# Reordering the last token steps on all five engines of an audio tower kernel

## The edit

In step 11 DVE handles the norm of tile 11 by itself and then tile 9's; POOL takes the roots of tile 11 (h) and of tile 10 (attention) before that of tile 9 and before weighing tile 8. The attention root of tile 11 stays at the head of step 13, while the weighing of tile 9 moves from step 12 to step 13. ACT does the norm of tile 9 in step 12 behind the norm and copy of tile 11, and in the later steps takes xfT before the exponential. DVE places the slots of tile 9 in step 13, behind h of tile 11, and mixes the slots of tile 10 with the ranks of tile 11 in step 14. PE transposes tile 10 before the positions of tile 9 and computes the last logits in step 13.

```diff
@@ -594,24 +594,42 @@
                 stand(pool)
                 pool.tensor_scalar(xf[t.slot(2)][0:R, D:ROW], wsel[0:R, 0:E], wfac[0:R, :], SCALE, ALU.mult, ALU.mult).then_inc(wts_ready, 1)

+            def rstd_a(t):
+                rstd(t, a_links, sq_done, mean_sq, 1.1920928955078125e-07, ve_a, rs_a, rs_a_ready)
+
+            def rstd_o(t):
+                rstd(t, o_links, var_o_ready, mv_o[:, 1:2], 1e-5, ve_o, rs_o[t.slot(2)], rs_o_ready, mv_o[:, 0:1], nm_o, xf_ready)
+
+            def rstd_h(t):
+                rstd(t, h_links, var_h_ready, mv_h[:, 1:2], 1e-5, ve_h, rs_h, rs_h_ready, mv_h[:, 0:1], nm_h, hx_ready, rs1_h)
+
             def rstd_x(t):
                 rstd(t, x_links, var_x_ready, mv_x[:, 1:2], 1e-6, ve_x, rs_x, rs_x_ready, mv_x[:, 0:1], nm_x, x_normed)

             def step(s):
-                rstd(s + -2, a_links, sq_done, mean_sq, 1.1920928955078125e-07, ve_a, rs_a, rs_a_ready)
+                if not final(s + -1):
+                    rstd_a(s + -2)
                 rstd_x(s + 2)
+                move_numbers(s + -4)
                 if not draining(s):
-                    move_numbers(s + -4)
                     invert_weights(s + -3)
+                if s.off == TILES + 1 and draining(s):
+                    invert_weights(s + -4)
+                    weigh_rows(s + -4)
                 rstd(s, t_links, var_t_ready, mv_t[:, 1:2], 1e-6, ve_t, rs_t, rs_t_ready)
                 if has(s + -2):
                     wait(pool, exp_done, (s + -2).n - 1)
-                rstd(s + -2, o_links, var_o_ready, mv_o[:, 1:2], 1e-5, ve_o, rs_o[s.slot(2)], rs_o_ready, mv_o[:, 0:1], nm_o, xf_ready)
-                if not draining(s):
+                if final(s):
+                    rstd_h(s)
+                    rstd_a(s + -1)
+                    rstd_o(s + -2)
                     weigh_rows(s + -3)
-                rstd(s, h_links, var_h_ready, mv_h[:, 1:2], 1e-5, ve_h, rs_h, rs_h_ready, mv_h[:, 0:1], nm_h, hx_ready, rs1_h)
-                if draining(s):
-                    move_numbers(s + -4)
+                else:
+                    rstd_o(s + -2)
+                    if not draining(s):
+                        weigh_rows(s + -3)
+                    rstd_h(s)
+                if draining(s) and s.off > TILES:
                     invert_weights(s + -3)
                     weigh_rows(s + -3)

@@ -784,22 +802,22 @@

             def drain(s):

-                if s.off == TILES:
-                    square(s + -2)
-                if s.off == TILES + 1:
-                    number_tokens(s + -4)
                 norm_h(s + -1)
                 copy_T(s + -1, xn_transposed, p_xnT, xnT, attn_done, xnT_copied)
-                exp(s + -3)
-                add_hx(s + -1)
-                if s.off != TILES + 1:
+                if s.off == TILES:
+                    norm_o(s + -3)
+                    exp(s + -3)
+                    add_hx(s + -1)
                     number_tokens(s + -4)
+                    square(s + -1)
+                copy_T(s + -2, xf_transposed, p_xfT, xfT, logits_done, xfT_copied)
                 if s.off == TILES:
                     norm_o(s + -2)
-                    square(s + -1)
-                copy_T(s + -2, xf_transposed, p_xfT, xfT, logits_done, xfT_copied)
-                if s.off != TILES:
-                    norm_o(s + -2)
+                else:
+                    exp(s + -3)
+                    if s.off == TILES + 2:
+                        norm_o(s + -3)
+                    number_tokens(s + -4)

             def number_tokens(t):

@@ -832,11 +850,14 @@
                     norm_x(s + 2)
                     copy_xT(s + 1)
                 add_hx(s + -1)
+                if final(s):
+                    square(s + -1)
                 copy_T(s + -2, xf_transposed, p_xfT, xfT, logits_done, xfT_copied)
                 if isinstance(s.i, int) and s.off == 2:
                     act_e.wait_ge(w_clsT_done, 1)
                     act_e.copy(w_clsT[:, :, :], p_logits[:, 0:KD * NE2].rearrange("p (k n) -> p k n", k=KD)).then_inc(w_clsT_copied, 1)
-                norm_o(s + -2)
+                if not final(s):
+                    norm_o(s + -2)

             def angles():

@@ -1163,10 +1184,8 @@
                 def hot_high(self):
                     self.hot(hot_hi, iota_hi1, hi1, [R, GROUPS, HI, EG]).then_inc(hot_ready, 1)

-            def place_slots(slots, read=True):
-
-                if read:
-                    slots.read()
+            def place_slots(slots):
+
                 slots.high()
                 slots.low()
                 slots.hot_low()
@@ -1182,29 +1201,61 @@

             def drain(s, norm_o, route, slots):

-                if norm_o:
+                if s.off == TILES:
+                    route.maximum()
                     norm_o.scale()
+                    route.scale_maximum()
                     norm_o.add()
-                if s.off <= TILES + 1:
-                    route.maximum()
-                    route.scale_maximum()
+                    low_xn(s + -1)
                     norm_o.stats()
                     norm_o.aggregate()
                     rank(route)
-                low_xn(s + -1)
-                if s.off == TILES:
                     route.weights()
-                    place_slots(slots)
+                    slots.read()
                 if s.off == TILES + 1:
+                    norm_o.scale()
+                    norm_o.add()
+                    norm_o.stats()
+                    route.maximum()
+                    norm_o.aggregate()
+                    route.scale_maximum()
+                    place_slots(Slots(s + -4))
+                    rank(route)
                     route.weights()
                     slots.read()
                 if s.off == TILES + 2:
                     route.maximum()
                     route.scale_maximum()
-                    place_slots(Slots(s + -4), False)
-                    rank(route)
+                    before_last = Slots(s + -4)
+                    before_last.high()
+                    before_last.low()
+                    before_last.hot_low()
+                    route.invert()
+                    route.bias()
+                    before_last.hot_high()
+                    route.best()
+                    route.strike()
+                    route.choose()
                     route.weights()
+                    slots.read()
                     place_slots(slots)
+
+            def last_step(s, norm_h, norm_o, slots):
+
+                norm_h.stats()
+                norm_h.aggregate()
+                low_xn(s + -1)
+                norm_h.centre()
+                norm_h.scale()
+                norm_h.stats_of_h()
+                slots.read()
+                norm_h.aggregate_h()
+                norm_o.stats()
+                slots.high()
+                norm_o.aggregate()
+                slots.low()
+                slots.hot_low()
+                slots.hot_high()

             def step(s):

@@ -1235,6 +1286,9 @@
                     route.strike()
                     route.choose()
                     route.weights()
+                if final(s):
+                    last_step(s, norm_h, norm_o, slots)
+                    return
                 if norm_h:
                     norm_h.stats()
                 if norm_o:
@@ -1591,7 +1645,8 @@
                     pe.wait_ge(w_clsT_copied, 1)
                 if has(s + -4) and not final(s + -3):
                     pe.wait_ge(pos_read, (s + -4).n + 1)
-                logits(s + -3)
+                if s.off != TILES + 2 or not draining(s):
+                    logits(s + -3)
                 embed(s, KX, 3 * KX)
                 add_bias(s)
                 if isinstance(s.i, int) and s.off == 1:
@@ -1600,17 +1655,20 @@
                 transpose_x(s + 1)
                 if draining(s):
                     mix(s + -1)
+                    transpose_d(s + -2, h2_ready, h2, p_xfT, (xfT_copied,), xf_transposed)
                     if s.off == TILES:
                         positions(s + -3)
                         table(s + -4)
-                    transpose_d(s + -2, h2_ready, h2, p_xfT, (xfT_copied,), xf_transposed)
-                    if s.off > TILES:
-                        if s.off == TILES + 2:
-                            positions(s + -4)
+                    if s.off == TILES + 1:
+                        logits(s + -2)
                         table(s + -4)
-                        if s.off == TILES + 2:
-                            pe.wait_ge(pos_read, (s + -3).n)
-                            positions(s + -3)
+                    if s.off == TILES + 2:
+                        positions(s + -4)
+                        table(s + -4)
+                        pe.wait_ge(pos_read, (s + -3).n)
+                        positions(s + -3)
+                    if s.off > TILES + 2:
+                        table(s + -4)
```

## The computation

```
h = layer_norm(layer_norm(x) @ W + b)                  # 1024 -> 512
a = layer_norm(h)
h = h + a + rmsnorm(a @ M) * norm_w                    # M: W_in, state weights, W_out in one matrix
xf = layer_norm(h)
logits = xf @ w_cls.T;  scores = softmax(logits)       # 64 entries
topk_idx = top_k(scores + bias, 8);  w = chosen scores / their sum * 1.5
each expert e < 32:  y = (silu(g) * u) @ w_down[e],  g, u = xf @ w_gate_up[e]
out = h + sum(w_r * y) * (1 + sum(w_z))                # w_z: weights of the entries >= 32
```

## Where the time went without the edit

| | us |
|---|---|
| median of 3 runs (lowest, highest) | 432.06 (431.62, 432.62) |
| profiled execution, its own time | 431.84 |
| span of its trace | 430.1 |

### One profiled run, no edit

How to read it: one execution, slowest core, us unless ns; L and a number is a source line. 1 busy time by engine, 2 the same in 40 slices (tenths; PEclk the granted TensorE clock), 3 DMA queues, 4 the chain that set the end, 5 groups by cost and what they waited for, 6 DMA issues and landing times.

```text
span 430.1 us, 7963 instructions
## 1 busy us (share of the span) xinstructions
PE 366.0 (85%) x1837; PEld 301.1 (70%) x1837; DVE 356.8 (83%) x743; ACT 283.4 (66%) x452; POOL 203.7 (47%) x357
## 2 busy tenths in 40 slices
PE   3899899999999999672599999999999999998000
PEld 3687787888888887451478888888888888886000
DVE  3999888999999978767489999999999999996042
ACT  3627247566656655445289999999999999995000
POOL 6322235566666655543725445545445567433100
PEclk9899999999999999785599999999999999999655
DMA  7993977267332111111379999999999999983599
GB/s 271 315 254 95 327 221 237 62 227 234 99 101 75 50 52 47 54 40 39 71 277 300 377 369 363 351 357 388 367 365 392 378 311 380 379 262 53 120 422 350
DMA packets 30554, 101.44 MB, mean 236 GB/s; under 512 B 6731, under 2 KB 7371, under 8 KB 25776
## 3 DMA queue, kind: packets, MB, share of 16 engines
q1 hardware_dynamic: 23552, 90.68, 57.4%
q0 software_dynamic: 6240, 10.10, 11.6%
q10 hardware_dynamic: 720, 0.21, 0.2%
HBM read 88.40 MB, written 18.28 MB: 248 GB/s over the span
## 4 chain that ended last, share of the span: by engine, by line
PE 44%; DMA 5%; DVE 2%; issue 1%; ACT 1%; SPq 1%; POOLq 0%; ACTq 0%; DVEq 0%
PE bank L1703 25%; PE bank L1727 12%; PE bank L1687 4%; DMA ring<-odd_sums 3%; PE bank L1712 2%; DMA sums<-xt,row_idx 1%; DMA small<-token_rows,slot_row 1%; SPq L501 1%; PE bank L1550 0%; DVE ring L1477 0%; ACT m_all L895 0%; DVE hot_lo L1155 0%; DVE attn L1056 0%; ACT id_lo L812 0%; DVE x L1392 0%
## 5 line engine op out<-in xcount | busy, mean ns | idle before, releaser
L1416 DVE TENSOR_TENSOR w_lo<-ring,w_hi 128x1024 fp32r<-128x1024 f32 x38 | 46.3, 1217 | 2.7 <-DMA small<-token_rows,slot_row 2.7
L1421 DVE TENSOR_TENSOR w_lo<-ring,w_hi 128x1024 fp32r<-128x1024 f32 x37 | 45.1, 1218 | 0.0
L1416 DVE TENSOR_TENSOR m_all<-ring,m_all 128x1024 fp32r<-128x1024 f32 x36 | 43.8, 1216 | 0.0
L1703 PE MATMUL bank<-m_all,late 128*128 128x512 f32 x144 | 41.4, 408 | 0.4 <-ACT m_all L895 0.2
L895 ACT CAST w_hi<-ring 128x1024 fp32r<-128x1024 f32 x38 | 40.1, 1056 | 0.0
L901 ACT CAST w_hi<-ring 128x1024 fp32r<-128x1024 f32 x37 | 39.4, 1064 | 0.0
L895 ACT CAST m_all<-ring 128x1024 fp32r<-128x1024 f32 x36 | 38.0, 1057 | 0.2 <-issue 0.2
L640 POOL DMA_INDIRECT small<-token_rows,slot_row x24 | 26.7, 1111 | 10.7 <-issue 10.7
L1703 PEld LDWEIGHTS bank<-m_all,late 128*128 128x128 f32 x144 | 25.8, 190 | 6.1 <-ACT m_all L895 1.2
L1539 PE MATMUL bank<-m_all,late 128*128 128x512 f32 x96 | 27.1, 427 | 0.7 <-ACT late L738 0.7
L1727 PE MATMUL bank<-w_hi,late 128*128 128x512 f32 x74 | 26.2, 434 | 1.1 <-ACT late L913 1.1
(11 more groups left out here) (267 smaller groups left out, 1055.7 us busy)
## 6 DMA issues: line engine op xcount, KB each, us to landing
ring<-in_L_ffn_w_gate_up_dram SPq DMA_DIRECT2D x37, 1024.0 KB, 7.7
ring<-in_L_ffn_w_down_dram SPq DMA_DIRECT2D x37, 512.0 KB, 9.0
xt<-in_x_dram SPq DMA_DIRECT2D x53, 64.0 KB
sums<-h SPq DMA_DIRECT2D x12, 256.0 KB, 2.1
odd_sums<-h SPq DMA_DIRECT2D x12, 256.0 KB, 3.3
token_rows<-xf SPq DMA_DIRECT2D x11, 272.0 KB, 2.1
ring<-sums SPq DMA_DIRECT2D x4, 736.0 KB, 8.1
ring<-odd_sums SPq DMA_DIRECT2D x4, 736.0 KB, 9.4
```

The costliest lines, as they stand in the source:

```text
L1416: dve.tensor_tensor(wgu_lo[u][:, half, :], wgu[w][:, half, :], wgu_hi[u][:, half, :], ALU.subtract).then_inc(wgu_lo_ready, 1)
L1421: dve.tensor_tensor(wdn_lo[u], wdn[w], wdn_hi[u], ALU.subtract).then_inc(wdn_lo_ready, 1)
L1703: last = pe.matmul(p_gu[u][:, :], (xeT_lo if part == 1 else xeT)[u][:, k, :], (wgu_lo if part == 2 else wgu_hi)[u][:, k, :], start=(part = ...
```

## On the chip

About level: a run takes 0.28% more time than it did.

| | before | changed |
|---|---|---|
| median us (lowest, highest, 20 runs each) | 431.83 (430.48, 432.62) | 433.09 (431.73, 434.23) |
| profiled execution, its own time | 431.84 | 431.73 |
| span of its trace | 430.1 | 430.0 |

The ratio is 1.0028, 95% interval 1.0018 to 1.0038: slower by 0.8 to 1.6 us. The two profiled executions are equally long by chance (the changed one is the fastest of its 20), so the traces are compared by stretches that begin at a common event. I use the start of the statistics of tile 11 (`st_t`), 171.96 us before and 171.34 us after; the order of each engine's list up to there is unchanged. The diff edits the lists of four engines (POOL, ACT, DVE and PE), not of all five.

A forecast was written before the change was run, and what follows sets the result against it. The prediction took the serial path through the last tile (tile 11) as the bound: -2.0 us up to h, +3.05 to the scaled maximum, -0.1 behind it, about +0.9 us, so 432.9 us, range 431.2 to 434.2.

The forecast's parts named there:

- The first half: Last tile's path up to its row h: h should start about 2.0 us earlier than 189.82.
- The forecast second half: From the end of h to the last tile's scaled maximum: 7.3 us against 4.25 before, 3.05 us more.
- The last term: Behind the weighing of tile 9: 1.3 us for the weights, the slot read and the maximum.
- From the maximum on: Behind the last scaled maximum: nearly the same order as before, 0.1 us shorter.
- xn of the last tile: Normalised row of tile 11 on ACT: 1.1 us earlier, with its root and statistics put first.
- The rate of TensorE: Last tile's eight mix matmuls: slow rate left in place, 3.78 us against 2.13 in the tile ahead.
- The strongest way to a faster kernel: Shorter TensorE gap keeps last mix fast, up to 1.65 us, weighing overlaps better: 430.9 us; faster by over 0.2%, chance 0.21.
- The attention root: rs_a of tile 11 on POOL: no longer held by weighing tile 9 after the square, 0.9 us sooner.

## Afterwards

### Why the prediction was right

The forecast was 432.9 us, slower by 0.9; measured was 433.09 us against 431.83, a ratio of 1.0028 (1.0018 to 1.0038). Direction and mechanism were right. That the number fits so closely is in part luck: the 0.9 us were added to 432.06 us, the median of three executions, while the step from 431.83 is 1.26 us; and two errors in the parts, told below, offset each other.

The forecast cut the path through the last tile (tile 11) at the end of its row h. The first half leads up to h, and the second from there to the last scaled maximum.

**The main cause.** The change stands POOL's weighing of tile 9 behind the token step of tile 9, and that step behind slots that DVE places only after the last tile's row h. POOL stood idle for 4.63 us between the last attention root and the token step, and then DVE waited 1.74 us for the weighing and 0.82 us for the last root behind it. From the end of h to the last scaled maximum it took 7.50 us instead of 4.24, +3.26 us, where the first half had won only 2.23. With POOL's weighing of tile 9 put ahead of the token step, and nothing else, the changed kernel took 430.42 us, a ratio of 0.9975 (0.9961 to 0.9989) to the kernel before: about 2.3 us came back, and what had been a loss was a gain.

**The forecast second half, 7.3 us.** It was summed from 3.1 us for slots and numbers, 0.3 for the token step, 2.6 for the weighing and 1.3 for weights, slot read and maximum. Measured were 3.12 (187.66 to 190.78), 0.31, 2.48 (191.09 to 193.57) and 1.59 (193.57 to 195.16), 7.50 together. The last term is the one 0.3 us short: DVE had done the weights, the slot read and the maximum at 194.33, and then waited for the last root, which stood behind the weighing on POOL. From the maximum on, the forecast had 0.1 us less than before; it was 0.25 less up to the first gather.

**The forecast first half, -2.0 us; measured -2.23.** The sum was close, its parts less so.
- xn of the last tile was to come 1.1 us sooner and came 0.54 sooner. This is the mis-sized term. The root for it did start 1.04 us sooner on POOL (4.43 us after the statistics of the last tile, against 5.47), but the new order put POOL's nm_h, the operation of that root that xn waits for, beside two 16-bit DVE operations, and it took 0.79 us instead of 0.27. With those two moved behind the next root, it took 0.27 us and xn came another 0.53 us sooner.
- The rate of TensorE was left as it was, and it gave back 0.7 us. Of that, 0.46 us came ahead of the mix: the last tile's four transposes took 0.66 us instead of 1.12. The twelve mix matmuls took 4.52 us instead of 4.77, and the first eight of them 3.57 instead of 3.78. The strongest way to a faster kernel was named as a shorter gap that keeps the mix at its fast rate, worth up to 1.65 us. PE's gap ahead of the transposes did shrink, from 2.31 us to 1.90, but those eight matmuls gave only 0.21 us. With the two DVE operations moved, the gap was 1.35 us and they took 3.57 us again. So a shorter gap alone did not do it.
- The attention root was to start 0.9 us sooner after its square; it does, by 0.95 (0.19 us behind the square instead of 1.14). With this part of the change alone, made to the kernel before, it took 430.68 us, a ratio of 0.9978 (0.9968 to 0.9988), 0.95 us less.

**Is it the slots of tile 9 on DVE behind h?** That is the rival account: DVE's own time for them, and not POOL's order. Those slots do add DVE work behind h, about 1.3 us, but the 2.3 us came back with them left where the change puts them. Put back ahead of h, together with ACT's numbering, and POOL's order left as changed, they gave 430.22 us, ratio 0.9971 (0.9960 to 0.9982): the weighing was then early for another reason, and what is left between the two repairs (0.9971 and 0.9975) is within their intervals. So the slots matter because POOL's numbers depend on them, and little through DVE's own time. Which of the two DVE waits on POOL would bind alone was not tried; both ended within 1.6 us of each other and go together.

**What stays open.** From the start of the last tile's statistics to the first gather the changed kernel loses 0.78 us in the traces, at the lower edge of the interval of the medians (0.8 to 1.6). Its traced execution is not a typical one. In 4 of its 20 executions, the traced one among them, the mean granted clock was 0.935 or 0.936 and the time 431.73 to 431.98 us; in the other 16 it was 0.925 to 0.932 and the time 432.45 to 434.23. No trace of those 16 was kept, so where the rest of the 1.26 us goes is not shown. The repaired kernels gain more by that stretch (1.75 and 1.97 us) than by their ratios (1.1 and 1.25). From the first gather to the end the six traces scatter from 225.0 to 226.3 us with the same code, and the statistics themselves start between 171.18 and 171.96 us. So some tenths of a microsecond outside the token steps are not explained by single traces.

### What to carry to other kernels

When a piece of work off the path is moved behind the late event, ask what it now waits for, and place it in its engine's list by when its own inputs are ready: the weighing's inputs were there at 184.70 us and POOL was free from 186.15, but it took the weighing up at 191.09, because an operation ahead of it in the list waited for something later. In an engine that runs its list in order, a short operation with a late input (here 0.22 us) costs all that stands behind it. A repair then can be one swap of two calls, and the idle time in the list of the engine that feeds the path, not its busy share, shows where.

### What the runs showed of the hardware

**POOL held by DVE.** The 128x1 operation nm_h on POOL took 0.27 us in the kernel before and 0.79 us in the changed one. There it started at 176.84, just behind DVE's hot_lo, and ended at 177.63, 0.05 us after DVE's hot_hi. With those two moved it took 0.27 us again. The two DVE operations overlap (the second starts at 177.16, the first ends at 177.24), and they held it as one. The Trainium skill's "SBUF — State Buffer", section "SBUF: two separate sides", says that DVE and GpSimd share a port pair which one of them holds for a whole instruction; a DVE operation with two SBUF inputs holds it so against a GpSimd operation that reads SBUF. By that rule, the trace agrees: both DVE operations read two SBUF tensors, and nm_h reads SBUF. It also agrees with 32-bit operands at 180.5 us of the changed kernel:

```profile
180.42 0.69 DVE L1088 TENSOR_TENSOR h<-attn,hx 128x512 f32<-128x512 f32 x1
180.50 0.75 POOL L592 TENSOR_SCALAR wfac<-wzn,winv 128x1 f32<-128x1 f32 x1 [0.22 <-POOL wzn L590]
```

Here wfac takes 0.75 us and ends 0.14 us after h. It takes 0.27 us at 192.74 us in the same trace, with DVE idle.

**TensorE's clock ahead of the last mix.** Stretches of 1 us: busy times of PE, PEld, DVE, ACT and POOL with counts, then granted clock (1.00 is the 2.4 GHz level, 0.50 the 1.2 GHz level), DMA share and GB/s. The kernel before:

```profile
178.00:179.00 1.00, 0.00 (x0) 0.00 (x0) 0.00 (x0) 0.17 (x1) 0.80 (x4) 0.70 0.72 272
179.00:180.00 1.00, 0.31 (x2) 0.31 (x3) 0.17 (x1) 0.64 (x1) 0.71 (x2) 0.50 0.02 7
185.00:186.00 1.00, 1.00 (x5) 0.72 (x4) 0.29 (x4) 0.24 (x1) 0.42 (x2) 0.89 0.00 0
```

The changed kernel:

```profile
178.00:179.00 1.00, 0.47 (x4) 0.42 (x4) 0.34 (x1) 0.48 (x1) 0.78 (x2) 1.00 0.00 0
179.00:180.00 1.00, 0.33 (x3) 0.14 (x1) 0.41 (x1) 0.59 (x1) 0.78 (x2) 0.83 0.00 0
183.00:184.00 1.00, 1.00 (x6) 0.80 (x5) 0.66 (x5) 0.00 (x0) 0.80 (x3) 0.97 1.00 376
```

In both, the clock falls to the lower level in a sparse stretch and returns while PE is fully busy. The moments can be estimated if each mean above is split between the two levels. Before, the clock fell at about 178.4 us, in the gap ahead of the last tile's transposes, and rose at about 185.2. In the changed kernel it fell at about 179.7 us, behind the transposes, and rose at about 183.1. Counted from the last tile's statistics the falls are 6.4 and 8.3 us away. That is why the transposes ran at the upper level (0.66 us against 1.12) and the first mix matmuls behind them did not. Why the fall came later is not shown. With the two DVE operations moved, the transposes started another 0.53 us sooner, and the fall stood at about 8.3 us all the same (mean 0.72 from 179 to 180 us of that trace), so their start did not set it.
